# Second edge layer of a graph network: batches of 32 steps, rows for 52 steps, products over the keys, fewer additions on GpSimd

## The edit

Maxima are found for lots of 32 steps, so on 128 partitions, and the operations of this are set between others instead of one behind the other. The labels come in chunks of 8 steps, and the relation's masks lie on 128 partitions. The product of key and query is written over the key, in place of a buffer of its own; 52 rows are held instead of 44. The sums run 12 steps behind the lot in which they stand. GpSimd adds 5 of 16 steps (before 7 of 16), and VectorE the rest. In the last 42 steps the messages are shared among ScalarE, VectorE and GpSimd. The factor that rescales the accumulator is put into a free part of a sum's bank. The core of the diff:

```diff
 def edges_second(nc, k, ctx, acc):
-    H, F, PH = H1, F1, BATCH * H1
+
+
+    H, F = H1, F1
+    LOTS2 = STEPS // LONG
+    PAIRS2 = LONG // QP
+    CHUNK = 8
+    CHUNKS = STEPS // CHUNK
+    CHUNK_PAIRS = CHUNK // QP
+    FIRST_SUM = 12
...
-    OWN, SPARE = 32, 12
+    OWN, SPARE = 40, 12
...
-    SHIFT = (OWN - (STEPS // SLOTS2 * SLOTS2 - SLOTS2 + 20)) % SLOTS2
+    SHIFT = (OWN - (STEPS - SLOTS2)) % SLOTS2
...
+    to_dst = [sb(f"to_dst{b}", [P, CHUNK * P], BF16) for b in two]
...
-    prod = [sb(f"prod{b}", [P, QP, D]) for b in two]
-    sc2 = sb("scores2", [P, P // H, H])
-    fwd = sb("fwd", [PH, P])
-    bwd = sb("bwd", [PH, P])
-    diff = sb("diff", [PH, P])
+    sc2 = sb("scores2", [P, LONG, H])
...
-    tip = sb("tip", [P, 2, BATCH])
+    tip = sb("tip", [P, 2, LONG])
...
+    NS = 3
     taken = [sb(f"taken{j}", [P, MW]) for j in range(NS)]
-    by_pool = [t for t in range(STEPS - 2 * BATCH + 8) if t % 2 and t % BATCH != BATCH - 1]
+    LAST_LOT = STEPS - LONG
+    TAIL = LAST_LOT - 10
+    by_pool = [t for t in range(TAIL) if t % BATCH in (1, 3, 7, 9, 13)]
+    pool_no = {t: j for j, t in enumerate(by_pool)}
+    message_of = {t: "act" for t in range(STEPS)}
+    for t in range(TAIL, LAST_LOT):
+        message_of[t] = "pool" if t % 2 else "act"
+    for t in range(LAST_LOT, STEPS):
+        message_of[t] = {0: "act", 2: "dve", 4: "act", 6: "dve"}.get(t % 8, "pool")
...
+    def message_by_tensor(eng, t):
+
+        row = rows_at(t, 1)[:, 0, :]
+        vals = row[:, D:2 * D].rearrange("p (h f) -> p h f", h=H)
+        return eng.tensor_tensor(vals, vals, row[:, plo:plo + H].unsqueeze(2).to_broadcast([P, H, F]), ALU.mult)
...
                 pool.wait_ge(added, t)
                 pool.tensor_tensor(acc[:, w[t % 8], :], acc[:, w[t % 8], :], taken[j % NS][:, :], ALU.add
                                    ).then_inc(added, 1)
-            if t + SLOTS2 < STEPS:
-                pool.wait_ge(summed, t + 1)
-                gather_row(t + SLOTS2)
+            pool.wait_ge(summed, t + 1)
+            gather_row(t + SLOTS2)
+        for t in range(STEPS - SLOTS2, STEPS):
+            if t % 8 == 0 or t == STEPS - SLOTS2:
+                w = load_windows(t // 8 * 8, 8)
+            if t in pool_no:
+                j = pool_no[t]
+                pool.wait_ge(copied, j + 1)
+                pool.wait_ge(added, t)
+                pool.tensor_tensor(acc[:, w[t % 8], :], acc[:, w[t % 8], :], taken[j % NS][:, :], ALU.add
+                                   ).then_inc(added, 1)
+            if message_of[t] == "pool":
+                pool.wait_ge(prob_in_rows, t // LONG + 1)
+                message_by_tensor(pool, t).then_inc(msg_ready["pool"], 1)
...
+        def masks(h):
+            b, m = h % 2, h * CHUNK // LONG
+            v.wait_ge(rel_in[b], (16 if b else 48) * (h // 2 + 1))
+            if h * CHUNK % LONG == 0:
+                c.inc(v.tensor_scalar(node0[m % 2][:, :], k.iota_row[0:H, :], to_dst[b][0:H, 0:1], None,
+                                      ALU.is_equal))
+            if b == 0:
+                typ = to_typ[h // 2 % 2]
+                c.inc(v.tensor_scalar(typ[:, :], typ[:, :], typ_no[:, 0:1], None, ALU.is_equal))
+                c.wait()
             v.tensor_scalar(to_dst[b][:, :], to_dst[b][:, :], k.iota_col[:, 0:1], None, ALU.is_equal
                             ).then_inc(masks_ready, 1)
...
         def score_multiply(m, q):
-            v.wait_ge(k.dve_steps, with_relation[m * PAIRS + q])
-            v.wait_ge(looked, m * PAIRS + (q + 1))
-            v.tensor_tensor(prod[q % 2][:, :, :], rows_at(m * BATCH + q * QP, QP)[:, :, 0:D], ps_q[q % 2][:, :, :], ALU.mult
-                            ).then_inc(look_used, 1)
+            v.wait_ge(k.dve_steps, with_relation[m * PAIRS2 + q])
+            v.wait_ge(looked, m * PAIRS2 + (q + 1))
+            keys = rows_at(m * LONG + q * QP, QP)[:, :, 0:D]
+            v.tensor_tensor(keys, keys, ps_q[q % 2][:, :, :], ALU.mult).then_inc(look_used, 1)
         def score_reduce(m, q):
             at = slice(q * QP, (q + 1) * QP)
-            v.wait_ge(look_used, m * PAIRS + (q + 1))
-            v.tensor_reduce(sc2[:, at, :], prod[q % 2][:, :, :].rearrange("p s (h f) -> p s h f", h=H), AX_X, ALU.add
+            v.wait_ge(look_used, m * PAIRS2 + (q + 1))
+            keys = rows_at(m * LONG + q * QP, QP)[:, :, 0:D]
+            v.tensor_reduce(sc2[:, at, :], keys.rearrange("p s (h f) -> p s h f", h=H), AX_X, ALU.add
                             ).then_inc(scored, 1)
...
+            c.inc(v.tensor_tensor_scan(fwd[:, :], cut[b][:, 0:P], ps_t[:, 0:P], ini_f, ALU.add, ALU.max))
+            c.inc(v.tensor_tensor_scan(bwd[:, ::-1], cut[b][:, P:0:-1], ps_t[:, P - 1::-1], ini_b, ALU.add, ALU.max))
+            return c.count
+
+        def ends_of_steps(m, made):
+            v.wait_ge(k.dve_steps, made)
+            v.tensor_scalar(tip[:, 0, :], k.mask4[:, :], fwd[:, P - 1:P], None, ALU.mult)
+            v.tensor_scalar(tip[:, 1, :], k.mask4[:, :], bwd[:, 0:1], None, ALU.mult).then_inc(tips, 1)
...
-        def add(m, s, w):
-            t = m * BATCH + s
+        def add(t, w):
             if t < 0 or t in pool_no:
                 return
             v.wait_ge(summed, t + 1)
+            if t % LONG == LONG - 2 and t + 2 < STEPS:
+                c.inc(v.tensor_copy(fac[:, :], bank[t % NB][:, FAC:FAC + H]))
             wait(v, added, t)
-            v.tensor_tensor(acc[:, w[s % 8], :], acc[:, w[s % 8], :], psm[t % NB], ALU.add).then_inc(added, 1)
+            v.tensor_tensor(acc[:, w[t % 8], :], acc[:, w[t % 8], :], psm[t % NB], ALU.add).then_inc(added, 1)
...
+        w = None
+        for m in range(LOTS2):
+            more = m + 1 < LOTS2
+            for q in range(PAIRS2):
+                first = m * LONG + 2 * q - FIRST_SUM
+                if more:
+                    score_add(m + 1, q)
+                if q == 1:
+                    v.wait_ge(transposed, 2 * m + 1)
+                    v.wait_ge(cut_in[m % 2], 16 * (m // 2 + 1))
+                    made = scans(m, NEG, NEG)
+                elif q == 2:
+                    made = across_steps(m)
+                elif q == 3:
+                    made = contexts(m)
+                elif q == 4 and m:
+                    factors(m)
+                elif q == 5:
+                    hot(m, 1)
+                elif q == 9:
+                    hot(m, 3)
+                elif q == 13:
+                    hot(m, 5)
+                if q == 0:
+                    score_reduce(m, PAIRS2 - 1)
+                elif more:
+                    score_reduce(m + 1, q - 1)
+                if q == 0 and m:
+                    hot(m - 1, 7)
+                elif q == 1:
+                    ends_of_steps(m, made)
+                elif q == 2:
+                    context_rows(m, made)
+                elif q == 3:
+                    made = reduce_contexts(made)
+                if q % 4 == 1 and (m + 1) * LONG // CHUNK + q // 4 + 1 < CHUNKS:
+                    masks((m + 1) * LONG // CHUNK + q // 4 + 1)
+                if more:
+                    score_multiply(m + 1, q)
+                if first >= 0 and first % 8 == 0:
+                    w = load_windows(first, 8)
+                if q == 2 and m:
+                    made = newest_maximum(m)
+                elif q == 3:
+                    v.wait_ge(k.dve_steps, made)
+                    made = scans(m, ini[:, 0:1], ini[:, 1:2])
+                if first == m * LONG and m:
+                    v.wait_ge(k.dve_steps, c.count)
+                    rescale(m, w[0])
+                add(first, w)
+                if q == 2 and m:
+                    fall_of_maximum(m, made)
+                elif q == 3:
+                    made = maxima(made)
+                add(first + 1, w)
+                if q == 3:
+                    differences(made)
+                if not more and q == 5:
+                    message(first + 4)
+                    message(first + 8)
+                elif not more and first >= LAST_LOT and first % 4 == 0:
+                    message(first + 10)
+        m = LOTS2 - 1
+        hot(m, 7)
+        for t in range(STEPS - FIRST_SUM, STEPS):
+            if t % 8 == 0:
+                w = load_windows(t, 8)
+            add(t, w)
+            if t % 4 == 0 and t + 10 < STEPS:
+                message(t + 10)
...
+        def add_up(t):
+            if t < 0:
+                return
+            m, s = t // LONG, t % LONG
+            q = s // GROUP
+            if s % GROUP == 0 and q % 2 == 0:
+                pe.wait_ge(scalar_hot, 5 * (m * HOTS + q // 2 + 1))
+            elif s % GROUP == 0:
+                pe.wait_ge(hot_ready, m * HOTS + q // 2 + 1)
+            if t >= NB and t - NB in pool_no:
+                pe.wait_ge(copied, pool_no[t - NB] + 1)
+            elif t >= NB:
+                pe.wait_ge(added, t - NB + 1)
+            if s == LONG - 2 and m + 1 < LOTS2:
```

(178 more changed lines are left out.)

262 lines of the change are left out of this document (71 added, 191 removed).

## What the kernel has to compute

```python
Q = (enh @ Wq + bq).reshape(N, H, D)      # H = 4 heads of 64
K = (enh @ Wk + bk).reshape(N, H, D)
V = (enh @ Wv + bv).reshape(N, H, D)
rel = rel_w[edge_relations]
mod_k = K[src] + 0.2 * rel[:, None, :]
scores = jnp.einsum('ehd,ehd->eh', Q[dst], mod_k) / D ** 0.5
seg_max = jax.ops.segment_max(scores, dst, num_segments=N)
ex = jnp.exp(scores - seg_max[dst])
denom = jax.ops.segment_sum(ex, dst, num_segments=N)
w = ex / denom[dst]
agg = jax.ops.segment_sum(w[:, :, None] * V[src], dst, num_segments=N)
```

## Baseline

| | before |
|---|---|
| time, median of 3 | 2074.78 us |
| time of the profiled execution | 2076.63 us |
| span of the profile | 2074.9 us |
| TensorE busy in the span | 1410.3 us (68%) |
| VectorE busy in the span | 1530.0 us (74%) |
| ScalarE busy in the span | 1154.3 us (56%) |
| GpSimd busy in the span | 1131.5 us (55%) |

### Its profile

How to read it: one execution, slowest core, us unless ns; L and a number is a source line. 1 busy time by engine, 2 the same in 40 slices (tenths; PEclk the granted TensorE clock), 3 DMA queues, 4 the chain that set the end, 5 groups by cost and what they waited for, 6 DMA issues and landing times. The chain is left out here.

```text
span 2074.9 us, 30456 instructions
## 1 busy us (share of the span) xinstructions
PE 1410.3 (68%) x7044; PEld 973.9 (47%) x7044; DVE 1530.0 (74%) x3908; ACT 1154.3 (56%) x4480; POOL 1131.5 (55%) x1161
## 2 busy tenths in 40 slices
PE   5455666766665259997857777778777777665176
PEld 4334444444444137774524555545555555353054
DVE  5567877878787933637778999999999998576143
ACT  2257666676666122322517888777888788532032
POOL 1477777777772200004178878788787884100555
PEclk9667777777777569998958988898888887766599
DMA  5644444444440045002487666666666664125464
GB/s 131 183 125 136 123 134 126 125 137 123 138 113 24 0 161 196 1 1 81 169 237 200 187 183 190 179 179 182 188 190 184 189 187 130 60 64 115 159 186 136
DMA packets 135424, 287.90 MB, mean 139 GB/s; under 512 B 24803, under 2 KB 66273, under 8 KB 135125
## 3 DMA queue, kind: packets, MB, share of 16 engines
q0 software_dynamic: 58192, 175.85, 30.3%
q1 hardware_dynamic: 77062, 110.11, 18.3%
HBM read 241.15 MB, written 48.86 MB: 140 GB/s over the span
## 5 line engine op out<-in xcount | busy, mean ns | idle before, releaser
L768 POOL DMA_INDIRECT e_rows<-h_rows,src_col x416 | 429.3, 1032 | 127.0 <-issue 124.3
L1176 POOL DMA_INDIRECT e_rows<-kv_rows,src_col x308 | 316.3, 1027 | 91.1 <-issue 50.3
L929 ACT ACTIVATE e_rows<-e_rows 128x32 f32<-128x32 f32 x1664 | 357.7, 305 | 0.8
L998 PE MATMUL e_sum<-e_rows,e_of_dst 128*128 128x264 f32 x832 | 292.1, 504 | 78.0 <-DVE e_rows L865 71.3
L1392 ACT ACTIVATE e_rows<-e_rows 128x64 f32<-128x64 f32 x1232 | 313.2, 335 | 0.6
L1468 PE MATMUL e_query<-q,e_to_dst 128*128 x1248 | 215.4, 312 | 68.0 <-DVE e_prod L1228 67.6
L998 PEld LDWEIGHTS e_sum<-e_rows,e_of_dst 128*128 128x128 f32 x832 | 194.7, 250 | 129.1 <-DVE e_rows L865 78.3
L1506 PE MATMUL e_sum<-e_rows,e_of_dst 128*128 128x260 f32 x616 | 208.7, 469 | 11.8 <-DVE acc L1298 5.9
L1468 PEld LDWEIGHTS e_query<-q,e_to_dst 128*128 128x128 bf16 x1248 | 123.3, 105 | 122.7 <-issue 84.0
L1189 POOL TENSOR_TENSOR acc<-acc,e_taken 128x260 f32 x172 | 127.8, 743 | 47.3 <-ACT e_taken L1428 24.2
L1506 PEld LDWEIGHTS e_sum<-e_rows,e_of_dst 128*128 128x128 f32 x616 | 124.4, 225 | 37.8 <-ACT e_rows L1392 12.9
(11 more groups left out here) (398 smaller groups left out, 2973.0 us busy)
## 6 DMA issues: line engine op xcount, KB each, us to landing
sorted_rows<-zeros SPq DMA_DIRECT2D x1, 14560.0 KB
rows<-sorted_rows SPq DMA_DIRECT2D x56, 260.0 KB, 3.2
e_rel<-step_rel SPq DMA_DIRECT2D x26, 512.0 KB, 4.1
e_to_dst<-step_rel SPq DMA_DIRECT2D x26, 512.0 KB
e_rows<-h_rows,src_col POOLq DMA_INDIRECT x416
e_to_typ<-step_typ SPq DMA_DIRECT2D x26, 256.0 KB
e_rows<-kv_rows,src_col POOLq DMA_INDIRECT x308
kv_rows<-kv SPq DMA_DIRECT2D x5, 768.0 KB, 3.6
```

The costliest lines, as they stand in the source:

```text
L768: pool.indirect_dma_start(out=g[t // BATCH % R][:, t % BATCH, :], out_offset=None, in_=k.h_rows[:, :], in_offset=bass.IndirectOffsetOnAxis ...
L929: ins = act.activation(x, x, ACT.Copy, scale=row[:, D + h:D + h + 1])
L998: pe.matmul(psm[t % NB], of_dst[q][:, s % GROUP, :], g[m % R][:, s, :], start=True, stop=True).then_inc(summed, 1)
L1176: pool.indirect_dma_start(out=rows_at(t, 1)[:, 0, :], out_offset=None, in_=k.kv_rows[:, :], in_offset=bass.IndirectOffsetOnAxis(ap=k.src_c ...
```

## Measured

Faster: a run takes 2.7% less time than it did.

The changed kernel takes 2019.25 us (median; 2017.31 to 2026.4), the kernel before 2076.18 us beside it. The ratio is 0.9725, with a 95% interval of 0.9687 to 0.9762: about 57 us less. The profiled execution took 2017.31 us, with a span of 2015.6 us.

What follows compares the result with a forecast made beforehand. VectorE, busy 94.70 of 100 us, was taken as the bound; 65, 9 and 10 us gained against 20, 8 and 4 us lost gave about 52 us less, 2022 us, between 1990 and 2050 in 8 cases of 10.

Steps and rivals of the forecast that it cites:

- VectorE sets the pace, and what leaves its queue shortens the layer: Steady part of the second edge layer: VectorE, busy 94.70 of 100 us, sets the pace; about 46 us leave its path.
- A lot of 32 costs what a batch of 16 did: VectorE's small operations for the maxima: length goes by free elements, not partitions; estimated 5 us a batch with the rescaling.
- 13 of 26 rounds vanish, about 65 us: Finding of maxima on VectorE, at an estimated 5 us a batch: 13 of 26 rounds vanish, about 65 us less.
- falls to half: 9 us less: Relation mask on VectorE, 735 ns a batch: falls to half, 9 us less.
- 55 additions come back for 20 us, with 8 us of waits between them: About 55 additions return from GpSimd to VectorE, 417 ns each minus overlap: 20 us more; waits between successive additions, 8 us more.
- 10 us gained in the tail, 4 us given back in the longer first lot: Tail grows from 28 to 44 steps, messages split over three engines: 10 us gained; first lot at gathers' pace: 4 us back.
- The danger named, gathers issued only 8 steps ahead of their use: Row gathers issued 8 steps before scoring, 16 before: VectorE might wait in each pair, ending near 2105 us; slower given 0.05.

## Review

### Why the prediction was right, and where it was not

2022 us was forecast and 2019.25 us measured. The main cause of the outcome is that maxima are found 13 times in lots of 32 steps instead of 26 times in batches of 16, on an engine that sets the pace: VectorE was busy for 94.70 of 100 us before. With the batches of 16 put back alone, the changed kernel took 2087.16 us, and with two waits mended that only this kernel had 2083.47 us, against 2019.25 us; the kernel before took 2079 to 2080 us beside them. All else of the change was in these two kernels and as a whole gained nothing without the longer lot: 32 steps took 54.7 and 54.6 us, as before the change (54.7 us). Of the 64 us between 2083.47 and 2019.25 us, 43 us are the maxima of 13 more rounds, 10 us one-hots that GpSimd's additions held up longer (0.8 us in 32 steps), and the rest isn't settled.

- "VectorE sets the pace, and what leaves its queue shortens the layer": held for the rounds. 32 steps fell from 54.7 to 50.4 us.
- "A lot of 32 costs what a batch of 16 did": held. A scan took 467 ns on 128 partitions and 462 ns on 64, and a whole round 3.7 us of VectorE's time against 3.55 us with the batches of 16 put back.
- "13 of 26 rounds vanish, about 65 us": mis-sized. The maxima took 10.6 us of VectorE in 32 steps before and 3.7 us after, 90 us less over 13 lots. Half of this, 3.4 us in 32 steps, is the halved count. The other 3.5 us come with the batches of 16 as well. 2.4 us of them are time for which three operations a batch stood still while GpSimd added (0.67, 0.61 and 0.53 us against 0.23, 0.16 and 0.21 us, 1.2 us a batch). The prediction took their recorded length for their own work. That these operations stood one behind the other was not the reason: packed again in lots of 32, they took 270, 178 and 204 ns, and the kernel 2025.68 us.
- The relation mask "falls to half: 9 us less": wrong. A mask of 1024 columns takes 500 to 516 ns, held-up cases included, and one of 2048 took 735 ns. There are fewer columns of relation, but the target masks come in twice as many pieces: masks took 3.0 us of 32 steps before and after.
- 55 additions come back for 20 us, with 8 us of waits between them: right for VectorE's own queue (1.7 us more additions in 32 steps, 22 us over 13 lots; 0.8 us more idle, 10 us; the waits of an addition for the one just before it rose from 6.1 to 14.9 us). It failed as the price of the smaller share. The step held that the smaller share of GpSimd (additions of 5 of 16 steps instead of 7) costs 28 us; with 7 of 16 put back, the changed kernel took 2053.15 us, 34 us more, since VectorE then waited 50.4 us instead of 16.1 us for GpSimd's additions, and the two held each other up (the end-of-step operation took 729 ns instead of 242 ns, and 33 of GpSimd's 164 additions over 800 ns). In the kernel before, the same smaller share alone moved the time from 2080.09 to 2084.3 us. So the share is worth something only together with the longer lots. With 7 of 16 GpSimd's additions (0.74 us each) and gathers (0.96 us each), with the short gaps between them, take 50.4 us of 32 steps by an estimate from the trace: all there is at the pace of the changed kernel (50.4 us), but not at the old one (54.7 us). How much of the 34 us is this full queue and how much the holding up, no run parts.
- 10 us gained in the tail, 4 us given back in the longer first lot: held as a sum. With all messages of the tail on ScalarE the kernel took 2032.4 us, 13 us more. The stretches ahead of the first round and behind the last grew by 20.2 us together, while the part between holds 16 steps less, which cost 27.2 us at the old pace: 7 us gained, 6 forecast.
- The danger named, gathers issued only 8 steps ahead of their use, didn't come: VectorE waited 2.7 us in all for gathered rows (9.1 us before).

That the sum came within 3 us of the measured time is in part luck, since errors offset each other: 25 us too little gained in the maxima, against 9 us of masks that weren't gained, 6 us lost on one-hots that weren't forecast (786 ns against 686 ns, held up by GpSimd's additions), and 4 us too little for the additions and their waits.

### What to carry to other kernels

A round of maxima took 3.55 us of VectorE on 64 partitions and 3.7 us on 128. So small operations that leave partitions unused are worth batching over all 128 on the engine that sets the pace: the same work then costs about half. Before small operations are priced by their recorded length, the same operation is to be looked up in places where the neighbour engine is quiet. A share of work handed to a helper engine is to be tuned again whenever the pace of the leading engine changes: the 5 of 16 that lost 4 to 7 us before was worth 34 us after.

### What the runs showed of the hardware

VectorE's operations that read only SBUF, with two inputs or as `tensor_scalar`, stood still while GpSimd added. The small ones ended within 0.04 us of the addition (0.67 us for an operation of 0.23 us), the one-hots some 0.56 us behind it (1.40 us instead of 0.68 us). Scans and products that read PSUM, and `tensor_reduce`, kept their length. Where VectorE's one-hot or mask began first, GpSimd's addition could be the one that stood still (up to 1.3 us instead of 0.74 us). The time stands inside the records and in no idle time. Which operation is hit depends on the step pattern: with batches of 16 put back it was the one-hots (926 ns for 686 ns). Taking away waits needn't shorten a queue: 12.0 us of waits for the factor went, and the waits for the sums grew by 9.8 us.
